# Applying the second norm of a tile on VectorE, among its router steps, in place of ScalarE

### Which function is being tuned?

```python
x = _layernorm(x + _L0_attn_ref(x, ...))   # state-space scan with convolution and gates ("ln1")
x = _layernorm(x + _L0_ffn_ref(x, ...))    # 8 small experts, top 2 by a router ("ln2")
x = _layernorm(x + _L1_attn_ref(x, W_q))   # attention without softmax, by the matrix x^T x
x = _layernorm(x + _L1_ffn_ref(x, ...))    # 8 experts of 512 hidden units, top 2, tokens sorted by expert

def _layernorm(x, axis=-1, eps=1e-05):
    m = jnp.mean(x, axis=axis, keepdims=True)
    v = jnp.var(x, axis=axis, keepdims=True)
    return (x - m) / jnp.sqrt(v + eps)
```

### What was edited?

For all eight tiles the four operations on `x2` move from ScalarE's table to VectorE's. VectorE enters them as a new step 12 in group 6 of a round, beside FRONT 5 (two operations) and MOE 4 (five router operations), and lets four passes of the weave go by before it waits for the factors.

```diff
 ACT_ROUND = (
...
-    ((MOE, 4, 2), (TAIL, 0, 3), (FRONT, 5, 0)),
+    ((MOE, 4, 2), (FRONT, 5, 0)),
     ((MOE, 5, 2), (TAIL, 1, 3), (FRONT, 6, 0)),
 )
 DVE_ROUND = (
...
-    ((FRONT, 5, 0), (MOE, 4, 2)),
+    ((FRONT, 5, 0), (MOE, 4, 2), (MOE, 12, 3)),
     ((SSD, 6, 1), (MOE, 5, 2), (TAIL, 1, 3)),
 )
...
+        LAG2 = 4
...
+        def ln_apply(dve, k, t, x, lag):
+
+            (_, _, rstd), sh = stats[k][t % len(stats[k])], shift[k][t % len(stats[k])]
+            for _ in range(lag):
+                yield
+            dve.wait_ge(s_ln[k][2], 4 * (t + 1))
+            for c in range(CH):
+                ins = nc.vector.tensor_scalar(x[:, c, :], x[:, c, :], rstd[:, c:c + 1], sh[:, c:c + 1],
+                                              ALU.mult, ALU.add)
+            ins.then_inc(s_norm[k], 1)
+            yield
...
             def tail(t, b, k):
-                if k == 0:
-                    ln_act(act, "ln2", t, x2)
-                else:
+                if k == 1:
                     act.wait_ge(s_tail, 2 * t + (1 if t < LATE else 2))
                     S.activation(x2T[:, t, :], ps[4 if t < LATE else 5][:, :], ACT.Copy).then_inc(s_x2T, 1)
...
+                elif k == 12:
+                    yield from ln_apply(dve, "ln2", t, x2, LAG2)
```

### What did one profiled run look like?

How to read it: one execution, slowest core, us unless ns; L and a number is a source line. 1 busy time by engine, 2 the same in 40 slices (tenths; PEclk the granted TensorE clock), 3 DMA queues, 4 the chain that set the end, 5 groups by cost and what they waited for, 6 DMA issues and landing times.

```text
span 652.7 us, 9115 instructions
## 1 busy us (share of the span) xinstructions
PE 509.4 (78%) x2615; PEld 407.5 (62%) x2615; DVE 417.5 (64%) x1183; ACT 370.5 (57%) x736; POOL 296.8 (45%) x366
## 2 busy tenths in 40 slices
PE   4775779898989898988567598899998988978300
PEld 2654567777777777877445476677886766766200
DVE  4829788888878787387432258867675667654214
ACT  4244646656666564345130455888887777976204
POOL 0223644353635443244776103877203784125745
PEclk9566988979888989669686799999999998989755
DMA  7033516060506050040111444588776898897532
GB/s 244 24 117 105 186 34 212 10 212 9 195 10 210 11 192 28 4 146 1 41 42 54 156 149 141 196 258 293 255 257 226 223 259 232 213 233 218 161 122 104
DMA packets 37632, 94.41 MB, mean 145 GB/s; under 512 B 9984, under 2 KB 10464, under 8 KB 36208
## 3 DMA queue, kind: packets, MB, share of 16 engines
q1 hardware_dynamic: 33488, 85.31, 41.8%
q0 software_dynamic: 4096, 8.53, 4.2%
HBM read 67.93 MB, written 32.95 MB: 155 GB/s over the span
## 4 chain that ended last, share of the span: by engine, by line
PE 47%; DVE 14%; POOL 13%; issue 8%; ACT 8%; DMA 8%; SPq 1%; DVEq 0%; ACTq 0%; POOLq 0%
PE ps L982 5%; PE ps L422 5%; PE ps L424 4%; PE ps L423 4%; DMA stage<-w_split 3%; PE ps L920 3%; PE ps L888 3%; POOL xs L1908 3%; POOL x_sorted L1889 2%; ACT x L637 2%; PE ps L1120 2%; PE ps L909 2%; POOL y_back L1896 2%; PE ps L1117 2%; DVE acc L1443 2%
## 5 line engine op out<-in xcount | busy, mean ns | idle before, releaser
L1889 POOL DMA_INDIRECT x_sorted<-x,pos x64 | 63.6, 993 | 21.4 <-issue 18.5
L1693 DVE TENSOR_TENSOR x_lo<-acc,x_hi 128x512 fp32r<-128x512 f32 x60 | 41.1, 687 | 45.3 <-ACT x_hi L1350 45.3
L422 PE MATMUL ps<-wst,stage 128*128 128x512 f32 x120 | 51.8, 432 | 13.6 <-DMA stage<-w_split 13.6
L1443 DVE SCALAR_TENSOR_TENSOR acc<-raw,convw_sb,acc 128x512 f32<-128x512 f32 x72 | 58.1, 809 | 6.5 <-ACT raw L1216 5.2
L637 ACT ACTIVATE x<-x,shiftln,rstdln 128x128 f32<-128x128 f32 x80 | 32.9, 488 | 36.7 <-POOL shiftln L631 36.7
L424 PE MATMUL ps<-wst,stage 128*128 128x512 f32 x120 | 48.6, 405 | 0.0
L423 PE MATMUL ps<-wst,stage 128*128 128x512 f32 x120 | 48.6, 405 | 0.0
L982 PE MATMUL ps<-Wu_sb,h 128*128 128x128 f32 x256 | 44.3, 326 | 2.7 <-DVE h L1557 2.7
L1346 ACT ACTIVATE acc<-ps,bsel 128x512 f32<-128x512 f32 x60 | 42.2, 703 | 6.9 <-PE ps L424 6.9
L982 PEld LDWEIGHTS ps<-Wu_sb,h 128*128 128x128 f32 x256 | 39.0, 231 | 7.0 <-DVE h L1557 3.5
L1896 POOL DMA_INDIRECT y_back<-xT_sb,dc x32 | 31.4, 982 | 25.4 <-DMA dc<-y_where 17.2
(11 more groups left out here) (282 smaller groups left out, 1548.4 us busy)
## 6 DMA issues: line engine op xcount, KB each, us to landing
stage<-w_split SPq DMA_DIRECT2D x60, 512.0 KB, 5.0
w_split<-wst SPq DMA_DIRECT2D x8, 1024.0 KB, 10.3
xg<-x_sorted SPq DMA_DIRECT2D x30, 264.0 KB, 4.2
x_sorted<-in_pad SPq DMA_DIRECT2D x6, 1056.0 KB, 8.5
rows<-decay_rows SPq DMA_DIRECT2D x8, 512.0 KB, 5.4
y_compact<-z SPq DMA_DIRECT2D x11, 256.0 KB
y_back<-z SPq DMA_DIRECT2D x9, 256.0 KB, 2.3
wraw<-in_w1T SPq DMA_DIRECT2D x8, 256.0 KB, 9.2
```

The lines of the kernel that those rows point to most:

```text
L422: pe.matmul(dst, a_hi, b_hi, start=start, stop=False)
L1443: s_tap.inc(V.scalar_tensor_tensor(out=a, in0=raw[:, i, k:k + TILE], scalar=convw_sb[:, i, k:k + 1], in1=a, op0=ALU.mult, op1=ALU.add))
L1693: V.tensor_tensor(h1_lo[i], h1[i], h1_hi[i].bitcast(F32), ALU.subtract).then_inc(s_hlo, 1)
L1889: L.indirect_dma_start(xs_d[b][:, :], bass.IndirectOffsetOnAxis(ap=pos[b][:, k, c:c + 1], axis=0), x3[b][:, c, :], None).then_inc(s_scat, 16)
```

### What were the times without the change?

| what | us |
|---|---|
| time, median of three runs | 649.29 |
| lowest, highest | 646.97, 651.95 |
| the profiled execution: time, span | 654.42, 652.7 |
| busy: TensorE, VectorE, ScalarE, GpSimd | 509.4, 417.5, 370.5, 296.8 |
| granted TensorE clock, mean of the span | 0.859 of full speed |
| ScalarE `x<-x,shiftln,rstdln` L637 (both norms of the rounds), 80 operations | 32.9 |
| TensorE waiting for L637 before L997, 6 times | 12.1 |
| TensorE waiting for L637 before L1000, twice | 10.8 |

### What was expected?

The end of a round was taken to bound the kernel, TensorE waiting for the normed tile. Six rounds at +1.8 us and the last two at -1.5 us summed to +0.3 us: 649.6 us, range 646.5 to 653.0 us.

### Faster or slower?

About level: a run takes 0.47% more time than it did.

The changed kernel takes 653.35 us (median of 22 runs, 648.39 to 658.63), the kernel before 649.61 us in the same series (22 runs, 645.21 to 655.7). The ratio is 1.0047 with a 95% interval of 1.0025 to 1.0068: slower by 3.1 us, between 1.6 and 4.4. The two profiled executions can't show this in their spans (652.2 us after, 652.7 before), because single executions spread over 10 us; what they show is each stage by itself.

A forecast was written before the change was run, and what follows sets the result against it.

The forecast's parts named there:

- The norm bounds the end of a round, and ScalarE's order of work, not the statistics, holds it there.: End of round 6: ScalarE empties a bank, then norms in 1.64 us; TensorE starts its transposes after 2.31 us idle.
- VectorE gives its other steps four turns before the norm, so the norm runs behind the router's last difference and its shorter duration is eaten.: Five full rounds and the sixth with sorting: four operations take 0.9 us, TensorE starts about 0.3 us later, +1.8 us.
- The last two rounds give 1.5 us back.: Last two rounds, norm on the chain that ended last: 0.9 us in place of 1.66 saves 0.75 us twice.
- ScalarE can't use the time it gains.: Full rounds: ScalarE's free time is no gain, since its copy of the transposed tile still waits for TensorE.
- The rival, VectorE held up beside GpSimd, 658.4 us.: Norm caught beside GpSimd's work by 1.1 us in each of eight tiles: 658.4 us; slower by over 1% had chance 0.13.

The follow-up runs named there:

- the one with the skip product first: Changed kernel with no pass of the weave let go by and the scan's last skip product moved ahead of that stretch: 655.47 us, ratio 1.0119 to the kernel before.

### Why was the prediction right in its range and short in its sum?

The forecast was no change to speak of, 649.6 us within 646.5 to 653.0, from a time before of 649.29 us. Measured were 649.61 us before and 653.35 us after in one series, slower by 0.47% (0.25 to 0.68). That ratio puts the forecast's 649.29 us at 652.3, inside the range and near its upper end; the median itself lies 0.35 us above it. The range came from the spread of the runs and not from the terms of the sum, so that it held is in part luck: the change in time was forecast as 0.3 us and was 3.1. The main cause is that in the six rounds 3 to 8 the norm ends later on VectorE than it did on ScalarE, and TensorE, which has nothing else to do there, starts its transposes that much later: it waited 15.0 us in six rounds, where it had waited 12.1. Two runs show it. With the change on those six tiles alone the wait was 15.0 us and the kernel took 654.47 us, ratio 1.0071 (1.0021 to 1.0122), so the loss arises in those rounds. With the norm pushed 1.1 us further back the wait was 21.2 us and the time 662.82 us (four runs, 656.21 to 666.5), so a later end of the norm is paid. A third run agrees: with the norm at the front of its stretch the wait before the transposes fell to 1.4 us a round and the time was 650.87 us, ratio 1.0008 (0.9959 to 1.0058), an interval that overlaps the changed kernel's. How much of the loss is VectorE's added work as such isn't settled: four operations that nobody reads, beside the unchanged norm, gave a ratio of 1.0009 (0.9968 to 1.005).

Point by point:

- *The norm bounds the end of a round, and ScalarE's order of work, not the statistics, holds it there.* Right. The factors lay ready at 222.37 us and VectorE used them at 225.43.
- *VectorE gives its other steps four turns before the norm, so the norm runs behind the router's last difference and its shorter duration is eaten.* Right in kind, and this is the loss. The size was off, and it is the term of the sum that failed: four operations were put at 0.9 us, from statistics operations of the same shape at 0.22 us each; they took 1.11 us. The delay of the transposes in a round was put at 0.3 us and measured 0.48 us (2.79 against 2.31 us of idle TensorE), 2.9 us over six rounds in place of 1.8.
- *The last two rounds give 1.5 us back.* Right in sign, too large. The norm took 1.24 and 1.11 us where ScalarE took 1.65 us twice, and TensorE's waits behind it fell from 10.8 to 9.9 us: 0.9 us. The same mis-sized term is the reason, four operations at 0.9 us.
- *ScalarE can't use the time it gains.* Right for the path: it does `wst` earlier and then waits for TensorE's transposes. With 1.6 us a tile taken off it the kernel did not become faster.
- *What stands behind the norm on VectorE was left out of the sum.* In the change as it is, it costs little: TensorE's output product of round 8 waits 1.05 us instead of 0.74 for its input, GpSimd's gate product `z`, which needs VectorE's skip product `xs` behind the norm. But it is the next bound. With the norm at the front of its stretch 1.36 us of the 1.4 us won were lost again to the wait for that product, and four idle operations beside the unchanged norm on ScalarE made the same waits 2.0 us longer.
- *The clock was left out too.* In rounds 5 to 7 TensorE was busy 94.03 us in place of 91.97 with the same matmuls, at a granted clock of 0.89 in place of 0.91. These are single executions, and one of the kernel before with four idle operations added, which was no slower by its times (ratio 1.0009), had 93.67 us at 0.90. How much of the 3.1 us is this term isn't settled.
- *The rival, VectorE held up beside GpSimd, 658.4 us.* It didn't happen here, since GpSimd is idle when the norm runs behind the last difference: the norm took 1.11 us in each of the six rounds. Its mechanism is real: started beside a gate product, the same norm took 2.05 us.

With the waits as measured, the sum of these terms is +2.9 - 0.9 + 0.3 = +2.3 us. The forecast had +1.8 - 1.5 = +0.3. Measured were 3.1 us (1.6 to 4.4). The agreement is no proof: the same two traces also show a wait of round 9 that shrank by 2.3 us, from 2.81 to 0.50, while TensorE's matmuls of that stretch took 2.9 us longer at a lower clock and the stretch itself 32.64 us in place of 32.53.

### What carries over to other kernels?

A wait that an engine's own queue order ends is not removed by moving the work to another engine: compare when each engine would *begin* the work, not only how long it takes there. Before moving work onto a busy in-order engine, list what stands behind it and by when it is wanted, since the second bound may lie a few tenths of a microsecond behind the first. Size an operation from rows of its own kind: statistics over 128x128 at 0.22 us were a poor stand-in for a scale and shift with two per-partition operands at 0.26 us from start to start and 0.34 us long.

### What did the runs show of the hardware?

VectorE and GpSimd hold each other up. With the norm put in the first pass it began beside GpSimd's gate product in rounds 6 and 7 and took 2.05 us there in place of 1.11, and GpSimd's shift operation (L632), which took 0.20 us in the changed kernel, took 0.77 us beside VectorE's product `xs`:

```profile
228.08 0.77 POOL L632 TENSOR_TENSOR shiftln<-shiftln,rstdln 128x4 f32<-128x4 f32 x1
228.10 0.68 DVE L1469 SCALAR_TENSOR_TENSOR xs<-xs,acc 128x512 f32<-128x512 f32 x1
```

The Trainium skill, "SBUF — State Buffer", section "SBUF: two separate sides", says that the two share one pair of ports as an exclusive lock, held for a whole instruction, for VectorE operations with two SBUF inputs or in a two-port mode. By that rule the traces agree: the router comparison, 0.18 us by itself, took 1.25 to 1.28 us wherever it began behind a gate product's start, in all seven kernels, and 0.18 us in the two rounds where it ran just ahead of it (rounds 6 and 7 with the norm in the first pass).

TensorE's granted clock can fall to half behind the wait. One-microsecond windows of the changed kernel. Each row is the stretch, its length, busy us and instructions of TensorE, its weight loads, VectorE, ScalarE and GpSimd, the granted TensorE clock, DMA share and GB/s:

```profile
225.60:226.60 1.00, 0.00 (x1) 0.00 (x1) 1.00 (x5) 0.15 (x1) 0.00 (x0) 1.00 0.00 0
226.60:227.60 1.00, 1.00 (x9) 1.00 (x10) 0.60 (x1) 0.31 (x1) 0.32 (x1) 1.00 0.00 0
227.60:228.60 1.00, 1.00 (x8) 1.00 (x8) 0.23 (x2) 1.00 (x4) 0.95 (x1) 0.61 0.00 0
228.60:229.60 1.00, 1.00 (x6) 1.00 (x5) 0.86 (x6) 1.00 (x5) 0.00 (x0) 0.50 0.00 0
...
231.60:232.60 1.00, 1.00 (x11) 0.95 (x10) 0.00 (x0) 0.12 (x1) 1.00 (x1) 1.00 0.00 0
```

TensorE idled 2.79 us, ran at 1.00 (2.4 GHz) for somewhat over a microsecond, then at 0.50 (1.2 GHz) though it was busy all the time, and is back at 1.00 at 231.6 us. With the norm in the first pass the one wait was split into 1.38 and 1.36 us with work between, and the clock stayed at 1.00 through the same part of round 6:

```profile
230.90:231.90 1.00, 0.91 (x8) 0.92 (x9) 0.93 (x5) 0.00 (x0) 0.00 (x0) 1.00 0.00 0
231.90:232.90 1.00, 1.00 (x10) 0.84 (x8) 0.97 (x4) 0.59 (x3) 0.00 (x0) 1.00 0.00 0
232.90:233.90 1.00, 0.07 (x1) 0.00 (x0) 1.00 (x3) 1.00 (x5) 0.89 (x1) 1.00 0.00 0
233.90:234.90 1.00, 0.57 (x5) 0.57 (x6) 0.90 (x4) 1.00 (x5) 0.38 (x1) 1.00 0.00 0
```

It does not fall each time. In rounds 3 to 6 of the seven traces it fell during the wait for the norm or within 2 us of its end in 4 of 8 rounds with one wait of 2.31 us (the kernel before, and the same with idle operations), in 14 of 16 with one wait of 2.6 to 3.8 us (the changed kernel, the one for tiles 0 to 5 alone, the one with the skip product first and the one with the norm 1.1 us later), and in none of 4 with two waits of about 1.4 us and work between them (the norm in the first pass).

The Trainium skill, "TensorE: Matmul & The Clock Gate", Part 1, calls the half clock the default state and says that activity releases it. The rows above agree in that the fall comes behind idle time and ends with TensorE busy.
